# Fused attention and mixture of experts on one core: preparing x, k and q a batch earlier, loading expert weights per iteration, and splitting the maxima on GpSimd

### What does this kernel compute?

```python
Q, K, V = heads(x @ Wq), heads(x @ Wk), heads(x @ Wv)   # x: (16, 512, 128) float32
scores  = einsum('bhqd,bhkd->bhqk', Q, K) / sqrt(8)
weights = softmax(where(causal_mask, -1e6, scores))
x  = layernorm(x + einsum('bhqk,bhkd->bhqd', weights, V) @ Wo + bo)
xn = layernorm(x) * gamma + beta
# the two best of 8 experts for each row, with gates from a softmax of xn @ Wg.T
out = sum_e gate_e * (gelu(xn @ W1[e] + b1[e]) @ W2[e] + b2[e])
x  = layernorm(x + out)
```

### Which lines change?

- x is loaded and transposed two batches ahead as before, but at step 2; kT follows at step 3 and qT at step 11, both for the batch two ahead (before: xT at step 11 and kT at step 15 for two ahead, qT at step 2 for the next batch). `xt` has two buffers for it.
- The stores of k and q are of the batch two ahead; the two placements of the next batch come first in SyncE's iteration. For the first batch both q and k go through SyncE (before: q through ScalarE's queue).
- The low parts on GpSimd move from steps 0 and 3 to 4 and 12, the second parts on VectorE from half steps 0 and 5 to 7 and 23, and `xbo` from step 15 to 13.
- The maxima are split on GpSimd instead of VectorE, at the head of steps 0, 4, 8 and 12.
- The experts' first weights are loaded straight into SBUF, one expert in each of the iterations 0 to 7; the second weights are copied inside HBM in the same iterations, and the padding rows are written there. Before, all copies to HBM were issued ahead of the iterations, and the first weights were read back in iteration 15.
- The two products and the two sums that make row numbers become one instruction each.

```diff
-        xt = sb("xt", [P, S])
+        xt = sb("xt", [P, 2, S])
...
-        MISC = {1: ("mT", 0, 1), 2: ("qT", 1, 0), 4: ("v", 1, 0),
-                5: ("mT", 0, 2), 6: ("uT", -1, 1), 8: ("aT", -1, 0), 9: ("mT", 0, 3), 10: ("nT", -2, 0),
-                11: ("xT", 2, 0), 12: ("wo", -1, 0), 13: ("mT", 1, 0), 14: ("uT", 0, 0), 15: ("kT", 2, 0)}
+        MISC = {1: ("mT", 0, 1), 2: ("xT", 2, 0), 3: ("kT", 2, 0), 4: ("v", 1, 0), 5: ("mT", 0, 2), 6: ("uT", -1, 1),
+                8: ("aT", -1, 0), 9: ("mT", 0, 3), 10: ("nT", -2, 0), 11: ("qT", 2, 0), 12: ("wo", -1, 0),
+                13: ("mT", 1, 0), 14: ("uT", 0, 0)}
...
+        def place_side(sp, b, what, k):
 
             name = "qk"[what]
             if b.value < 2:
                 sp.wait_ge(sem(f"filled{b.parity}"), 16 * 2)
             for part in range(3):
                 need(sp, sem(f"{name}_stored{part}"), 16, b, 16, sem("sp_passed"))
+            need(sp, sem(f"{name}_placed{k}"), 16, b, 0, sem("sp_passed"))
             to = kside[:, b.parity] if what else qside[b.parity]
             of = qk_d[b.parity, what].rearrange("m y k n -> (y k) m n")
-            for k in range(2):
-                sp.dma_start(to[:, 4 * k:4 * k + 4], of[:, 4 * k:4 * k + 4]).then_inc(sem(f"{name}_placed{k}"), 16)
+            sp.dma_start(to[:, 4 * k:4 * k + 4], of[:, 4 * k:4 * k + 4]).then_inc(sem(f"{name}_placed{k}"), 16)
...
+        def load_x(sp, i):
+            b = i.plus(2)
+            if not b.exists(NB):
+                return
+
+            need(sp, sem("xbo_ready"), 1, i, 1, sem("sp_passed"))
+            need(sp, ready("xT"), 1, i, 1, sem("sp_passed"))
+            sp.dma_start(xin[:, b.parity], x_rows[bass.ds(b.value * S, S), :].rearrange(
+                "(i p) d -> p i d", p=P)).then_inc(sem(f"x_in{b.parity}"), 16)
+
+        def store_parts(sp, b, what):
+            if not b.exists(NB):
+                return
+            for part in range(3):
+                store_side(sp, b, what, part)
 
         def body_sp(sp, i):
             nxt, prev, ahead = i.plus(1), i.plus(-1), i.plus(2)
-            if ahead.exists(NB):
-
-                need(sp, sem("xbo_ready"), 1, i, 1, sem("sp_passed"))
-                need(sp, ready("xT"), 1, i, 1, sem("sp_passed"))
-                sp.dma_start(xin[:, ahead.parity], x_rows[bass.ds(ahead.value * S, S), :].rearrange(
-                    "(i p) d -> p i d", p=P)).then_inc(sem(f"x_in{ahead.parity}"), 16)
             if nxt.exists(NB):
 
-                first = not i.loop and i.value < 0
-                for part in range(3):
-                    store_side(sp, nxt, 1, part)
                 need(sp, sem("scores_ready"), UNITS, i, 0, sem("sp_passed"))
-                place_side(sp, nxt, 1)
-                if not first:
-                    for part in range(3):
-                        store_side(sp, nxt, 0, part)
-                    place_side(sp, nxt, 0)
-            if i.loop or i.value < NB:
+                for k in range(2):
+                    for what in (1, 0):
+                        place_side(sp, nxt, what, k)
+            store_parts(sp, ahead, 1)
+            if i.value < NB:
                 store_attention(sp, prev)
                 load_attention(sp, prev)
                 store_x2(sp, prev.plus(-1))
+            store_parts(sp, ahead, 0)
+            if 0 <= i.value < E:
+                prepare_experts(sp, i.value)
+            load_x(sp, nxt)
+
+        def prepare_experts(sp, e):
+
+            if e == 0:
+                sp.wait_ge(sem("zrow_ready"), 1)
+            for k in range(2):
+                row = BASE[k] + E * REG[k] + e * P
+                sp.dma_start(rows_d[row:row + P, :], zrow[:, :]).then_inc(sem("pad_tiles"), 16)
+            sp.dma_start(w1_s[:, e], w1[e]).then_inc(sem("experts_in"), 16)
+            sp.dma_start(w2_d[e], w2[e]).then_inc(sem("experts_out"), 16)
...
-            body_sp(sp, At(-1, 1, False))
+            load_x(sp, At(-1, 1, False))
+            first = At(0, 0, False)
+            store_parts(sp, first, 1)
+            store_parts(sp, first, 0)
+            for k in range(2):
+                for what in (1, 0):
+                    place_side(sp, first, what, k)
...
-            for k in range(2):
-                for e in range(E):
-                    row = BASE[k] + E * REG[k] + e * P
-                    sp.dma_start(rows_d[row:row + P, :], zrow[:, :]).then_inc(sem("pad_tiles"), 16)
-
-            sp.dma_start(w1_d, w1).then_inc(sem("experts_out"), 16)
-            sp.dma_start(w2_d, w2).then_inc(sem("experts_out"), 16)
+            store_parts(sp, At(1, 1, False), 1)
+            store_parts(sp, At(1, 1, False), 0)
+            load_x(sp, first)
...
-                    sp.wait_ge(sem("experts_out"), 16 * 2)
-                    for e in range(E):
-                        sp.wait_ge(sem("scores_ready"), UNITS * (NB - 1) + e)
-                        sp.dma_start(w1_s[:, e], w1_d[e]).then_inc(sem("experts_in"), 16)
...
+            def split_max(b, g):
+
+                if not b.exists(NB):
+                    return
+                need(pool, sem("max_taken"), AUNITS, b, 6 * (g + 1))
+                need(pool, ready("mT"), 4, b, g)
+                of = negmax[:, g % 2].rearrange("p q (e f) -> p q e f", e=2)
+                pool.tensor_copy(mhl[:, :, :, 0, :].rearrange("p q f e -> p q e f"), of).then_inc(sem("max_split"), 1)
+                need(pool, sem("max_split"), 8, b, 2 * g + 1)
+                pool.tensor_tensor(mhl[:, :, :, 1, :].rearrange("p q f e -> p q e f"), of, mhl[:, :, :, 0, :].rearrange("p q f e -> p q e f"), ALU.subtract).then_inc(
+                    sem("max_split"), 1)
+
             def body(i):
                 nxt, prev, rb, late = i.plus(1), i.plus(-1), i.plus(-2), i.plus(-3)
                 for h in range(NH):
+                    if h % 4 == 0:
+                        split_max(*((i, 1), (i, 2), (i, 3), (nxt, 0))[h // 4])
...
-                    if nxt.exists(NB) and nxt.value > 0 and h in (0, 3):
-                        low_parts(nxt, int(h == 0))
+                    if i.plus(2).exists(NB) and h in (4, 12):
+                        low_parts(i.plus(2), int(h == 4))
...
-                    if nxt.exists(NB) and h == 15:
+                    if nxt.exists(NB) and h == 13:
...
             def middle(act, h, i, nxt, prev, rb):
+                ahead = i.plus(2)
                 if h == 0 and nxt.value == 0:
                     copy_x(act, nxt)
                     first_part(act, nxt, 1)
-                if h == 2 and nxt.exists(NB):
                     first_part(act, nxt, 0)
-                    if nxt.value == 0:
-                        place_first_q(act, nxt)
-                if h == 11 and i.plus(2).exists(NB):
-                    copy_x(act, i.plus(2))
-                if h == 15 and i.plus(2).exists(NB):
-                    first_part(act, i.plus(2), 1)
+                if ahead.exists(NB):
+                    if h == 2:
+                        copy_x(act, ahead)
+                    if h in (3, 11):
+                        first_part(act, ahead, int(h == 3))
...
+            misc(At(-2, 0, False), "qT", 2, 0)
...
+                if n % 6 == 0 and part == 0:
+
+                    need(dve, sem("max_split"), 8, b, 2 * (n // 6) - 2)
...
-            def split_max(b, g, low):
-                if not b.exists(NB):
-                    return
-                if not low:
-                    need(dve, sem("max_taken"), AUNITS, b, 6 * (g + 1))
-
-                    need(dve, ready("mT"), 4, b, g)
-                    nc.vector.tensor_copy(mhl_of(0), negmax[:, g % 2].rearrange("p q (e f) -> p q e f", e=2)).then_inc(sem("max_split"), 1)
-                else:
-                    need(dve, sem("max_split"), 8, b, 2 * g + 1)
-                    nc.vector.tensor_tensor(mhl_of(1), negmax[:, g % 2].rearrange("p q (e f) -> p q e f", e=2),
-                                            mhl_of(0), ALU.subtract).then_inc(sem("max_split"), 1)
...
-                lambda b: [V.tensor_tensor(p1, m1, place, ALU.mult), V.tensor_tensor(p2, m2, place, ALU.mult)],
+                lambda b: [V.tensor_tensor(rows2, both, place.unsqueeze(1).broadcast_to([P, TOPK, QB, E]), ALU.mult)],
...
-                    V.tensor_reduce(slot[:, b.parity, 0], p1, AX.X, ALU.add)
-                    V.tensor_reduce(slot[:, b.parity, 1], p2, AX.X, ALU.add).then_inc(sem("slot_ready"), 1)
+                    V.tensor_reduce(slot[:, b.parity], rows2, AX.X, ALU.add).then_inc(sem("slot_ready"), 1)
...
-                        if nxt.exists(NB):
-                            if at == 0:
-                                second_part(nxt, 1)
-                            if at == 5:
-                                second_part(nxt, 0)
+                        if at == 0 and nxt.value == 0:
+                            second_part(nxt, 1)
+                            second_part(nxt, 0)
```

(51 more changed lines are left out.)

### Where does the old version spend its time?

How to read it: one execution, slowest core, us unless ns; L and a number is a source line. 1 busy time by engine, 2 the same in 40 slices (tenths; PEclk the granted TensorE clock), 3 DMA queues, 4 the chain that set the end, 5 groups by cost and what they waited for, 6 DMA issues and landing times.

```text
span 1117.9 us, 29444 instructions
## 1 busy us (share of the span) xinstructions
PE 904.4 (81%) x9185; PEld 578.5 (52%) x9185; DVE 765.6 (68%) x2002; ACT 681.8 (61%) x1402; POOL 685.5 (61%) x1018
## 2 busy tenths in 40 slices
PE   2688989989989988989988887678878878998860
PEld 1234444444444443444443443377878867997750
DVE  0678878888878878878887889534434453467754
ACT  1266768767767767768766768344644634556652
POOL 6134547786676676777786776365464455457774
PEclk9899999999999999999998999899999999999985
DMA  7835325335335335335335244431222222266515
GB/s 190 243 107 154 100 84 169 128 89 170 127 90 172 125 88 166 130 89 170 128 88 167 94 130 123 128 81 57 64 61 65 62 72 68 65 192 189 168 54 169
DMA packets 169224, 134.63 MB, mean 120 GB/s; under 512 B 52843, under 2 KB 155282, under 8 KB 169009
## 3 DMA queue, kind: packets, MB, share of 16 engines
q1 hardware_dynamic: 154848, 112.74, 33.9%
q0 software_dynamic: 8704, 17.06, 4.5%
q10 hardware_dynamic: 5520, 2.95, 1.1%
HBM read 73.65 MB, written 63.24 MB: 122 GB/s over the span
## 4 chain that ended last, share of the span: by engine, by line
PE 49%; DVE 16%; DMA 12%; issue 9%; POOL 7%; ACT 5%; another core or an unknown queue 1%; DVEq 0%; SPq 0%; ACTq 0%; POOLq 0%
PE ring L1192 11%; PE ring L1176 11%; PE ps_v L1113 7%; DVE negmax L1223 7%; DMA qk_d<-qarea 6%; PE ring L1050 4%; PE ring L1081 4%; ACT probs L752 3%; DMA qarea<-qk_d 2%; DMA qodd<-qk_d 2%; PE ring L1096 2%; PE ps_m L927 2%; PE ps_m L943 2%; PE ps_m L938 2%; PE ps_m L978 1%
## 5 line engine op out<-in xcount | busy, mean ns | idle before, releaser
L1223 DVE TENSOR_REDUCE negmax<-ring 128x2 f32<-128x1024 f32 (+3 forms) x512 | 408.9, 816 | 112.3 <-PE ring L1096 103.1
L752 ACT ACTIVATE probs<-ring 128x768 f32<-128x768 f32 (+1 forms) x384 | 335.0, 879 | 142.7 <-PE ring L1050 126.5
L620 POOL TENSOR_SCALAR_AFFINE_SELECT probs<-probs 128x512 f32<-128x512 f32 x256 | 163.2, 638 | 204.9 <-ACT probs L752 202.5
L876 ACT ACTIVATE vpad<-ring,b_s 128x128 f32<-128x128 f32 x576 | 163.5, 369 | 162.4 <-PE ring L1176 111.7
L657 POOL DMA_INDIRECT y_d<-vpad,xs x144 | 148.5, 1031 | 149.3 <-DVE vpad L1507 92.9
L1113 PE MATMUL ps_v<-probs,vpad 128*32 128x512 f32 (+3 forms) x2048 | 187.0, 452 | 6.0 <-POOL probs L620 6.0
L1176 PE MATMUL ring<-vpad,w_t 128*128 128x128 f32 x1152 | 160.2, 283 | 32.1 <-issue 31.7
L1192 PE MATMUL ring<-qarea,vpad 128*128 x1152 | 161.2, 284 | 17.5 <-ACT vpad L876 8.9
L1176 PEld LDWEIGHTS ring<-vpad,w_t 128*128 128x128 f32 x1152 | 143.8, 196 | 39.1 <-issue 38.7
L1192 PEld LDWEIGHTS ring<-qarea,vpad 128*128 128x128 f32 x1152 | 142.8, 195 | 25.8 <-issue 22.9
L634 POOL DMA_INDIRECT rows_d<-xn,slot x128 | 129.0, 1008 | 25.9 <-issue 24.7
(11 more groups left out here) (182 smaller groups left out, 1210.2 us busy)
## 6 DMA issues: line engine op xcount, KB each, us to landing
kside<-qk_d SPq DMA_DIRECT2D x32, 512.0 KB, 5.1
qk_d<-qarea SPq DMA_DIRECT2D x31, 384.0 KB, 5.6
xs<-rows_d SPq DMA_DIRECT2D x144, 66.0 KB
qodd<-qk_d SPq DMA_DIRECT2D x16, 512.0 KB, 3.9
probs<-y_d SPq DMA_DIRECT2D x16, 512.0 KB
qk_d<-qarea SPq DMA_DIRECT2D x31, 256.0 KB, 4.9
qarea<-qk_d SPq DMA_DIRECT2D x14, 512.0 KB, 3.9
xin<-L_attn_x SPq DMA_DIRECT2D x16, 256.0 KB, 2.9
```

Of the source, the lines that this page charges most:

```text
L620: pool.affine_select(out=diag, in_=diag, pattern=[[0, 4], [1, P]], compare_op=ALU.is_ge, fill=0.0, base=0, channel_multiplier=-1).then_inc ...
L752: nc.scalar.activation(of_unit(h // 2, part), ring[:, 2 * part % 3, :, (0, P, P)[part]:S], ACT.Exp, scale=SCALE).then_inc(sem("exp_done"), 1)
L876: ins = nc.scalar.activation(ht[:, n % 4, c, :], ps_a[:, n % 4, c * P:(c + 1) * P], ACT.Gelu_apprx_tanh, bias=b1_s[:, bass.ds(e, 1), c:c + ...
L1223: ins = nc.vector.tensor_reduce(negmax[:, n // 6 % 2, qb, s:s + 2], ring[:, (2 * n + 1) % 3, :, c0:c0 + nk], AX.X, ALU.max, negate=True)
```

### What were the times without the change?

| quantity | value |
|---|---|
| median of 3 runs | 1118.43 us (1109.01 to 1119.94) |
| the profiled execution's own time | 1120.29 us |
| its span in the profile | 1117.9 us |
| TensorE (PE) busy | 904.4 us, 81% |
| VectorE (DVE) busy | 765.6 us, 68% |
| GpSimd (POOL) busy | 685.5 us, 61% |
| ScalarE (ACT) busy | 681.8 us, 61% |
| mean granted TensorE clock | 0.958 |
| start of kT's product (L938) in two neighbouring iterations | 331.56 us and 372.77 us |
| GpSimd's mask of the diagonals (L620), 256 times | 163.2 us busy, mean 638 ns; 204.9 us idle before it |
| VectorE's maxima (L1223), 512 times | 408.9 us busy, mean 816 ns |

### What was predicted before the run?

The prediction took TensorE to set the attention's 41.2 us iteration; 53.6 us of its waits removed less 24 us given back left about 30 us gained, so 1088 us, with a range of 1062 to 1116 us.

### Did it help?

Run time went up by 0.83%.

The changed kernel took 1126.36 us (median of 13 runs, 1124.4 to 1130.75), the kernel before 1119.03 us (median of 13 runs): a ratio of 1.0083, with a 95% interval of 1.0058 to 1.0107. The time went up by 7 us, where 30 us less had been forecast.

What follows compares the result with a forecast made beforehand.

Steps and rivals of the forecast that it cites:

- The waits for q from HBM and kT's wait for the division go: TensorE in the attention: 27.5 us of waits for q read back and 19.8 us at kT go; 53.6 us with the start.
- the waits for the transfer of the maxima of this side: At the start, TensorE's wait of 6.3 us for the maxima's transfer should go, as expert copies no longer run beside it.
- About 24 us are given back: Steps 6 to 13, GpSimd loaded: nT waits 0.8 us in each of 15 iterations, 12 us; the same again for mT and wo.
- VectorE is relieved of the splits: In the attention, VectorE no longer does the splits of the maxima, of which one half takes 0.44 us.
- The strongest way to the other side: GpSimd limits steps with scatters; four mT wait about 1 us: 60 us lost, about 1131 us; slower by over 1%: chance 0.12.
- The expert tiles do not change: In the expert stage after the attention, the tiles should not change; no gain or loss was booked.

### Why was the prediction wrong?

**The main cause.** The change gives its gain away by splitting the maxima on GpSimd. With the splits alone put back on VectorE the kernel took 1104.85 us instead of 1126.36; with the sum of x and the bias at step 12 in both, 1091.34 us with the splits on VectorE and 1119.72 us with them on GpSimd, a cost of 28.4 us; with that sum at its old step 15 in both, 1122.81 us with the splits on VectorE and 1138.47 us on GpSimd. In the pair at step 12, 11.6 us of the cost are idle time of TensorE, and 15.8 us are the same products taking longer at a lower clock. The two halves of a split take 0.26 and 0.27 us, so it is not slow; it is late. At the border of two iterations VectorE had the last maximum at 373.27 us, and GpSimd, whose queue first held the norm's series and a mask, began the split at 375.78 us. TensorE's next work stands behind mT, the transpose of the split maxima, and TensorE waited 24.6 us for splits in the whole span. That the place in the queue makes the split late is read from the trace. One run agrees: with the sum at step 15, where it stands just ahead of a split, these waits doubled to 49.2 us. No run moved the split forward in GpSimd's queue.

**The second cause.** The sum of x and the bias was moved from step 15 to 13. There it overlaps a small routing instruction on VectorE, which lasts 1.90 us instead of 0.58 and holds up the maxima behind it. In the kernel before, this move alone cost 24.9 us (1143.67 against 1118.78 us): TensorE's waits for maxima rose from 6.0 to 31.1 us, its idle time did not grow, and its products took 26.0 us longer. In the changed order, with the splits on VectorE, step 12 instead of 13 gave 13.5 us (1104.85 to 1091.34), all of it in the time of the products, though another routing instruction was then held for 1.72 us and the waits for the maxima stayed at 53.9 us. Why the clock is kept better there stays open.

With both mended the time is 1091.34 us, close to the 1088 us that had been forecast, but not by the forecast's terms. It had 30 us of waits gained and no term for the clock; here TensorE idled 20.1 us less than before (193.4 against 213.5 us), and its products took 8.9 us less (895.5 against 904.4 us).

**The step that failed** is the adding up, 53.6 us of waits removed less 24 us of waits added. TensorE's idle time fell by 12.6 us and not by 30, because new waits for VectorE's maxima, 34.9 us more than before, stood at nothing in it; and the clock, which cost 20.9 us, stood at nothing too. Step by step:

- *The waits for q from HBM and kT's wait for the division go, 53.6 us with the start.* They went: none of the two was left in the trace after, and the waits for the transfer of the maxima of this side, with the long one at the start, fell from 6.6 us to 0.4 us. But other waits took their place, so that they were not time gained. The start gained more than the forecast had: the score product behind that transfer began 11.3 us sooner.
- *About 24 us are given back: nT and mT behind GpSimd, wo behind qT.* The size was not far off and the parts were: 24.6 us for mT, 7.2 us for nT (2.9 before) and 0.8 us for wo. The forecast read the splits as added work on GpSimd, and not as a place in its queue, here behind more than 4 us of the norm's series.
- *VectorE is relieved of the splits.* It was (busy 752.5 us instead of 765.6), and still TensorE's waits for its maxima rose from 6.0 to 40.9 us. This is the term that is missing. Moving the sum was in the diff, and the forecast gave it no price. The moved sum of x and the bias is not all of it: with it at step 15 and the splits on GpSimd these waits were still 25.7 us, and in the fastest kernel 53.9 us. VectorE now waits 31.3 us for ScalarE's copies of q and k instead of 10.2 us; whether that is the rest was not tried.
- *The clock.* The forecast added up waits only. TensorE waited 12.6 us less in the end, and its products took 20.9 us longer, at a granted clock of 0.92 instead of 0.98 from 200 to 650 us. With the splits on VectorE and the sum at step 12 the clock was 1.00 there and the products took 895.5 us instead of 925.3.
- *The strongest way to the other side: GpSimd limits the steps with scatters, all four mT wait about 1 us, about 1131 us.* The time was close (1126.36), and GpSimd was rightly named, but the closeness is in part luck: it was 27 waits, with a mean of 0.9 us, and not all four in each iteration; the rest came through VectorE and the clock. A chance of 0.12 was too low for a rival priced so near the gain.
- *The expert tiles do not change.* Right: 402.0 and 398.9 us from the stage's first transpose to the end.

The early x, k and q are not a gain by themselves. With the splits on VectorE and the sum at its old step 15 the kernel took 1122.81 us, since x's transpose then waited 30.3 us for its load. The early order needs the sum early, and at a step where the clock is kept; of the two tried, 12 and 13, step 12 was the better. What the weights spread over the iterations and the single instruction for row numbers are worth was not tried alone.

### What carries over to other kernels?

Before work is moved to an engine with idle time, look at what stands ahead of it in that engine's queue and who waits behind it in order: a split of half a microsecond, four times in an iteration, cost 28 us here, more of it through TensorE's clock than through its waits. Where TensorE's waits are short and close together, price a change by the granted clock as well as by the waits: one moved instruction of 1.28 us, run once in an iteration, cost the kernel before 24.9 us while TensorE's idle time stayed the same. Do not book a wait that goes as time gained before you know what the engine waits for next: 53.6 us of waits were to go here, and TensorE's idle time fell by 12.6 us. And list every move in a diff with the instructions that will run beside it, the ones that look harmless too.

### What did the runs show of the hardware that was not expected?

A VectorE instruction of 128x32 elements, 0.17 us at its shortest, lasted 1.90 us (median of 16) beside GpSimd's sum of 128x512 elements. In the row shown it began during a scatter and ended just behind the sum; it did not slip in between the scatter that ended at 369.05 us and the sum that began at 369.07 us. Moving the sum moved the hold to another instruction: 1.72 us for the second routing instruction with the sum at step 12. The Trainium skill, page "SBUF — State Buffer", section "Who interferes with whom", says that a VectorE instruction with two SBUF inputs contends with a GpSimd instruction that reads SBUF, and that the port pair which the two engines share is an exclusive lock. The trace agrees: both instructions held up (1.91 and 1.72 us) take two inputs from SBUF, while in the kernel before a maximum of 1024 elements, read from PSUM, took its usual 1.23 us beside this sum of GpSimd. The product for row numbers has two such inputs as well, and made into one instruction it took 1.03 us (median) instead of two times 0.18 us; whether its new neighbour on GpSimd does that was not tried.

TensorE's clock fell without any long pause. The timeline of the changed kernel, with TensorE's idle time before each row in brackets:

```profile
371.49 0.39 PE L1075 MATMUL ring<-qarea,kside 64*128 64x512 bf16 x2 [1.22 <-DVE negmax L1252]
...
373.33 0.34 PE L1075 MATMUL ring<-qarea,kside 64*128 64x384 bf16 x2 [1.12 <-DVE negmax L1252]
...
374.56 0.50 PE L1075 MATMUL ring<-qarea,kside 64*128 64x256 bf16 x4 [0.62 <-DVE negmax L1252]
```

The last row runs at the lower clock already (0.50 us, against 0.34 us for the same products elsewhere), which then lasted for most of the time up to 381 us. The timeline of the kernel with the splits on VectorE and the sum at step 12:

```profile
355.18 0.34 PE L1061 MATMUL ring<-qodd,kside 64*128 64x256 bf16 x4 [1.53 <-DVE negmax L1235]
...
358.28 0.34 PE L1061 MATMUL ring<-qarea,kside 64*128 64x384 bf16 x2 [0.89 <-DVE negmax L1235]
359.62 0.34 PE L1061 MATMUL ring<-qarea,kside 64*128 64x256 bf16 x4 [0.73 <-DVE negmax L1235]
```

Waits of slightly more in all (3.15 us against 2.96 us), with more products between the first two, left the clock at 1.00. But two iterations later, in the same kernel, nearly the same waits (1.53, 0.91 and 0.72 us, at 437 to 442 us, with the same products between them) were followed by a clock of 0.50 from 444 to 446 us. So the filled stretch alone does not decide; what does stays open. The Trainium skill, page "TensorE: Matmul & The Clock Gate", section "HAM oscillation — how this bites in real kernels", describes a loop in which the clock is lost and regained in every pass; there the gap in each pass is one wait for a transfer. The trace agrees in the loss and the return alone: the granted clock went from 1.00 to 0.50 and back at the border of the two iterations shown, but behind three short waits for VectorE.
